# Penalty of the edges: the diagonal moved from TensorE's products into a constant block that VectorE multiplies by

## The chip, the cores and the metric

The kernel runs on one NeuronCore of a Trainium2 chip. The metric is the device time of one launch in microseconds (us). In the text TensorE is PE in the profile, VectorE is DVE, ScalarE is ACT, GpSimd is POOL, and SyncE is SP; PEld is TensorE's loading of weights, which overlaps its products. A "bank" is one of the accumulator banks into which TensorE writes.

## The reference

The input is a batch of 32 graphs with 256 nodes each: features x (32, 256, 128) in fp32 and an integer matrix adj (32, 256, 256) with entries 0 or 1, about 3% of them 1. Four graph layers follow each other, each behind a layer norm and a relu and each added to x. The change touches only the mask of the first layer, an attention with 8 heads:

```
eye = jnp.eye(N, dtype=bool)[None]
allowed = (adj > 0) | (jnp.swapaxes(adj, 1, 2) > 0) | eye
scores = jnp.einsum('bhqd,bhkd->bhqk', q * scale, k)
scores = jnp.where(allowed[:, None], scores, -jnp.inf)
attn = jax.nn.softmax(scores, axis=-1)
...
ff = jax.nn.relu(x @ W1.T + b1) @ W2.T + b2      # with two layer norms and residuals around it
```

So a pair of nodes is allowed if there is an edge in either direction, and each node may look at itself. Layers 2 and 4 are graph attentions of the usual kind (a logit of one node plus one of the other, leaky relu, mask by adj, softmax, weighted sum), layer 3 picks its score by the kind of edge. Their masks come from adj alone and do not change.

## The kernel before

A graph's 256 nodes are T = 2 tiles of P = 128 rows, one row a partition. The kernel is written engine by engine. On each engine small functions, one for a step of one graph (`Graph` holds its number k), are called in an order written out by hand: `beginning` fills the pipeline, `iteration` is run 24 times, and `ending` drains it. In an iteration `at(2)` is the graph that lies two behind the newest one, and some eleven graphs are in work at once. So each engine's order is fixed, and waits on semaphores tie the engines together. Rings of buffers let a step of one graph run ahead of the next step's reader.

The mask of a graph is made in four steps:
- `edges` (VectorE, L1460): edge_b = 1 where adj > 0, in bf16, 128x512 for the whole graph.
- `adj_both` (TensorE, L2170): sums in one bank for each of the two row tiles. The first product (L2179, 256 columns) copies edge_b through the identity; two products (L2181, 128 columns each) add its transpose; one more (L2183, 128 columns) adds the identity itself at the diagonal block. The sum is 0 just where a pair is not allowed.
- `penalty0` (VectorE, L1469): pen0 = -2^53 (MASKED) where the sum is 0, else 0. Being done frees the bank.
- pen0 is read by `max_chunk` (VectorE, L1501), which takes the row maxima of the masked scores, and by `turned_chunk` (TensorE, L2244), which adds it to the transposed scores ahead of the exponential on ScalarE (L863, result pT).

In the profile the banks of these steps are called small, pen0 is pen, and the identity is identb. `scores_chunk` is L2216; `turn` is L2112; `weigh_values` is L2261, and its result is copied by ScalarE to o_sb (L872). `rest_of_qk` is L1487, the layer norms' statistics are L1448 and L1457, y_rel is written at L815. `relations_back` (L1595) copies adj_b after a turned block.

Each function of the mask is called once for each graph: in the fill, `adj_both` of graphs 0, 1 and 2 stands in a row, and TensorE must wait for `penalty0` of one graph before it may write the same bank for the next. In the iterations `adj_both(at(2))` stands behind `weigh_values(at(5))` and in front of `turned_chunk(at(4), 0)`.

At the very start `first_weights` (VectorE, L1397) copies the turned weights Wqkv and Wo (wqkvT, woT) out of the banks; TensorE then forms a product with woT for the bias, and VectorE adds it (bo_all, L1409). wqkv_in holds Wqkv as it was loaded and is not read after TensorE has turned it.

## Time and profile before

| | |
|---|---|
| median of 3 executions | 865.57 us |
| lowest, highest | 865.51, 866.31 us |
| the profiled execution, its time | 866.3 us |
| its span in the trace | 864.5 us |
| mean granted clock of TensorE | 0.977 of full |
| busy: PE, DVE, ACT, POOL | 93%, 82%, 84%, 58% |

The span is cut here in 40 slices of 21.6 us; each digit is the busy share of a slice in tenths:

```profile
PE   3689999999999999999999999999999999998653
DVE  3676888889989999888989899988889998856532
ACT  1157799999999999999999999999999999998642
```

The first four or so slices are the fill, the last five the drain, and all between is the steady part. How the rest is read: a chain of waits follows the end of the program back, at each step to what released it; a row of it gives the start and the length of a piece in us. In a timeline a row gives start, length, engine, line, operation, output<-inputs, and in brackets how long the engine idled before it and what ended that.

### The profile page before, as it was taken

The numbers are of one execution on the slowest core, as the hardware profiler recorded it, in microseconds if no ns is written. First come the engines' busy times: TensorE is split into PE (matmuls) and PEld (weight loads), VectorE is DVE, ScalarE is ACT, GpSimd is POOL, SyncE is SP. The second block draws the span as 40 slices with busy tenths as digits, with TensorE's granted clock in tenths as the row PEclk, the third lists the DMA queues.
The fourth block names the chain that finished last, engine by engine and source line by source line (L and its number), as shares of the span: only waits on it lengthen the run. The fifth ranks groups of instructions, "written<-read, shape, count | busy, mean of one in ns | idle before, by whom it ended". The sixth has DMA issues, their size and how long they took to land.

```text
span 864.5 us, 23875 instructions
## 1 busy us (share of the span) xinstructions
PE 799.8 (93%) x6424; PEld 653.1 (76%) x6424; DVE 706.6 (82%) x3125; ACT 727.1 (84%) x1857; POOL 498.7 (58%) x1129
## 2 busy tenths in 40 slices
PE   3689999999999999999999999999999999998653
PEld 2456788888888888888888888888888888776442
DVE  3676888889989999888989899988889998856532
ACT  1157799999999999999999999999999999998642
POOL 3345666666666676666666666766666664445311
PEclk9999999999999999999999999999999999999785
DMA  4532332332333222232333322222323213000000
GB/s 104 147 100 77 75 65 71 63 81 82 80 82 74 63 76 68 65 78 65 81 81 81 82 64 77 73 69 64 78 67 93 69 57 75 2 8 8 7 7 12
DMA packets 91923, 57.66 MB, mean 67 GB/s; under 512 B 10896, under 2 KB 87696, under 8 KB 91792
## 3 DMA queue, kind: packets, MB, share of 16 engines
q1 hardware_dynamic: 90016, 55.29, 25.4%
q8 instruction: 54, 0.88, 0.5%
q10 hardware_dynamic: 1776, 0.85, 0.4%
q14 instruction: 77, 0.63, 0.3%
HBM read 39.07 MB, written 16.78 MB: 65 GB/s over the span
## 4 chain that ended last, share of the span: by engine, by line
PE 84%; DVE 5%; issue 5%; ACT 4%; POOL 1%; DMA 1%; SPq 0%; POOLq 0%; DVEq 0%; ACTq 0%
PE small L2112 13%; PE small L2387 10%; PE small L2306 7%; PE o_ps L2261 6%; PE small L2294 6%; PE small L2362 6%; PE s_ps L2216 6%; PE st_ps L2246 6%; PE st_ps L2244 6%; PE small L2193 4%; PE small L2320 3%; PE small L2363 3%; PE small L2203 2%; PE small L2283 2%; PE small L2179 1%
## 5 line engine op out<-in xcount | busy, mean ns | idle before, releaser
L1501 DVE CUSTOM_DVE_ANT_0 masked<-s_ps,pen 128x256 bf16<-128x256 f32 x512 | 191.3, 417 | 9.0 <-PE s_ps L2216 8.9
L863 ACT ACTIVATE pT<-st_ps 128x512 f32<-128x512 f32 x256 | 151.7, 613 | 18.7 <-PE st_ps L2246 18.5
L1617 DVE COPY_PREDICATED u_rel<-rel_is,small 128x512 f32<-128x512 uint16 x128 | 94.0, 735 | 21.1 <-PE small L2363 17.6
L2216 PE MATMUL s_ps<-ks,qs 96*128 96x256 bf16 x512 | 98.6, 278 | 1.1 <-DVE mx L1501 1.0
L2246 PE MATMUL st_ps<-qs,ks 98*128 98x256 bf16 x512 | 98.7, 273 | 0.0
L2244 PE MATMUL st_ps<-pen,identb 128*128 128x512 bf16 x256 | 97.8, 382 | 0.0
L2362 PE MATMUL small<-hT_rel,hTa 128*128 128x256 f32 x256 | 80.4, 396 | 1.0 <-ACT vals_gat L916 0.5
L2246 PEld LDWEIGHTS st_ps<-qs,ks 98*128 98x128 bf16 x512 | 50.6, 99 | 33.7 <-issue 0.8
L2387 PE MATMUL small<-vals_gat,prT_gat 128*128 128x129 f32 x512 | 72.7, 285 | 1.6 <-ACT prT_gat L975 1.6
L603 POOL TENSOR_TENSOR x<-u_elu,x 128x256 f32<-128x256 f32 x32 | 23.3, 728 | 82.4 <-DVE u_elu L1667 82.4
L2387 PEld LDWEIGHTS small<-vals_gat,prT_gat 128*128 128x128 f32 x512 | 63.2, 194 | 9.4 <-ACT prT_gat L975 8.6
L941 ACT ACTIVATE hTa<-hT_rel,rel_c 128x256 f32<-128x256 f32 x128 | 68.6, 543 | 0.1
L2294 PE MATMUL small<-x1T,w1T 128*128 128x256 f32 x256 | 67.7, 390 | 0.6 <-ACT u_gat L929 0.5
L964 ACT ACTIVATE pr_gat<-e_gat,nm_gat 128x256 f32<-128x256 f32 x128 | 61.7, 565 | 3.6 <-DVE nm_gat L1582 3.5
L2306 PE MATMUL small<-w2T,hid 128*128 128x128 f32 x512 | 64.5, 279 | 0.1
L2306 PEld LDWEIGHTS small<-w2T,hid 128*128 128x128 f32 x512 | 59.6, 192 | 4.4 <-ACT hid L906 3.9
L2261 PE MATMUL o_ps<-pT,v_aug 128*32 128x256 f32 x1024 | 61.9, 382 | 0.2 <-ACT pT L863 0.2
L2216 PEld LDWEIGHTS s_ps<-ks,qs 96*128 96x128 bf16 x512 | 49.7, 99 | 13.5 <-DVE mx L1501 4.6
L929 ACT ACTIVATE u_gat<-small,vals_gat 128x256 f32<-128x256 f32 x128 | 56.1, 512 | 4.0 <-PE small L2112 2.0
L815 ACT ACTIVATE y_ln<-r,shift_ln,rstd_ln 128x128 f32<-128x128 f32 x128 | 57.9, 517 | 1.9 <-POOL shift_ln L492 1.6
L815 ACT ACTIVATE y_gat<-x,shift_gat,rstd_gat 128x128 f32<-128x128 f32 x128 | 57.1, 509 | 2.2 <-POOL shift_gat L492 2.1
L906 ACT ACTIVATE hid<-small,b_c 128x256 f32<-128x256 f32 x128 | 55.4, 502 | 1.9 <-PE small L2294 1.7
(167 smaller groups left out, 2357.6 us busy)
## 6 DMA issues: line engine op xcount, KB each, us to landing
scratch_dram<-parts SPq DMA_DIRECT2D x32, 384.0 KB, 2.3
qs<-scratch_dram SPq DMA_DIRECT2D x192, 64.0 KB, 2.9
ks<-scratch_dram SPq DMA_DIRECT2D x192, 64.0 KB, 3.0
adj_i<-in_adj_dram SPq DMA_DIRECT2D x32, 256.0 KB, 3.4
x<-in_x_dram SPq DMA_DIRECT2D x32, 128.0 KB, 3.2
out_dram<-x SPq DMA_DIRECT2D x32, 128.0 KB, 1.9
hid<-in_L_gnn_W_dram ACTq DMA_DIRECT2D x2, 256.0 KB, 6.4
qs<-mT SPq DMA_DIRECT2D x32, 8.0 KB
```

The lines of the kernel that those rows point to most:

```text
L815: act.activation(dst[:, t], src[:, t], ACT.Identity if name in ("ln1", "ln2") else ACT.Relu, scale=rstd_t[name][:, v, t:t + 1], bias=shift ...
L863: act.activation(pT[:, n % R_PT], st_ps[:, s % 2], ACT.Exp, scale=QK_SCALE).then_inc(exp_done, 1)
L1501: ins = dve.tensor_tensor_reduce(masked[:, t, i], s_ps[:, t, i], pen0[:, g.place(R_PEN0), t], -1.0, -LOWEST, ALU.add, ALU.min, mx[:, g.pla ...
L2112: return pe.transpose(dst, src, ident[:])
L2216: ins = pe.matmul(s_ps[:, t, i], qs[0:MROW, vs, h0 + i, t * P:(t + 1) * P], ks[0:MROW, vs, h0 + i, :], start=True, stop=True, skip_group_c ...
L2244: pe.matmul(st_ps[:, s % 2], identb[:], mask, start=True, stop=False, skip_group_check=True)
L2246: ins = pe.matmul(st_ps[:, s % 2, i], ks[0:KROWS, vs, h0 + i, t * P:(t + 1) * P], qs[0:KROWS, vs, h0 + i, :], start=False, stop=True, skip ...
L2261: ins = pe.matmul(o_ps[32 * j:32 * j + 32, half], v_aug[:, g.place(R_V), t, 4 * half + j], pT[:, n % R_PT, j % 2], start=(t == 0), stop=(t ...
L2294: ins = pe.matmul(bank(use)[:, i * N:(i + 1) * N], w1T[:, 2 * b + i], x1T[:, g.place(2)], start=True, stop=True)
L2306: ins = pe.matmul(bank("ffn_out")[:, t * P:(t + 1) * P], hid[:, g.place(R_HID), f, t * P:(t + 1) * P], w2T[:, f], start=(f == 0), stop=(f ...
L2362: pe.matmul(bank(use)[:, 0:N], hTa[:, r, 0:P], h, start=True, stop=True)
L2387: ins = pe.matmul(bank(use)[:, t * N:t * N + 1 + D], prT_t[name][:, g.place(R_PRT), c, t * P:(t + 1) * P], v, start=(c == 0), stop=(c == T ...
```

## The change

The identity's product at the diagonal (L2183) is left out of `adj_both`; the last of the products that add the transpose now closes the sum. In place of the constant -2^53, `penalty0` multiplies the outcome of the comparison by a block `apart` that holds -2^53 everywhere and 0 at the diagonal. Its operation becomes scalar_tensor_tensor in place of tensor_scalar. `apart` lies in the first half of wqkv_in's place, as bf16, and is written once, at the start of VectorE's program: a fill of 128x512, and two operations of 128x128 that compare the identity with 0. `penalty0` of graph 0 waits for it.

```
--- before.py
+++ after.py
@@ -114,6 +114,7 @@
         ident = sb("ident", [P, P])
         minus_half = sb("minus_half", [P, T])
         wqkv_in = sb("wqkv_in", [P, 3, P])
+        apart = wqkv_in[:, 0:2].rearrange("p s n -> p (s n)").bitcast(BF16).rearrange("p (t n) -> p t n", t=T)
         wo_in = sb("wo_in", [P, P])
         g1w_in = sb("g1w_in", [P, P])
         g3w_in = sb("g3w_in", [P, P])
@@ -204,6 +205,7 @@
         second_loaded = sem("second_loaded")
         ident_zeroed = sem("ident_zeroed")
         ident_ready = sem("ident_ready")
+        apart_ready = sem("apart_ready")
         halves_ready = sem("halves_ready")
         wide_zeroed = sem("wide_zeroed")
         ones_ready = sem("ones_ready")
@@ -1405,6 +1407,13 @@
                                 .rearrange("p (s n) -> p s n", s=3))
                 dve.tensor_copy(woT[:], s_ps[:, 0].rearrange("p a n -> p (a n)")[:, 3 * P:4 * P])\
                     .then_inc(first_copied, 1)
+
+                dve.memset(apart, MASKED).then_inc(apart_ready, 1)
+                dve.wait_ge(apart_ready, 1)
+                dve.wait_ge(ident_ready, 2)
+                for t in range(T):
+                    dve.tensor_scalar(apart[:, t, t * P:(t + 1) * P], identb[:], 0.0, MASKED, ALU.is_equal, ALU.mult)\
+                        .then_inc(apart_ready, 1)
                 dve.wait_ge(bo_folded, 1)
                 dve.tensor_tensor(bo_all[:], o_ps[:, 0, 0:P], bo_b[:], ALU.add).then_inc(bo_ready, 1)
 
@@ -1472,8 +1481,11 @@
                 dve.wait_ge(filled["adj_both"], g.done())
                 if g.has(R_PEN0):
                     dve.wait_ge(st_filled, g.past(R_PEN0, 8))
-                dve.tensor_scalar(pen0[:, g.place(R_PEN0)], bank("adj_both")[:, :].rearrange("p (t n) -> p t n", t=T),
-                                  0.0, MASKED, ALU.is_equal, ALU.mult).then_inc(emptied["adj_both"], 1)
+                if not g.has(1):
+                    dve.wait_ge(apart_ready, 1 + T)
+                dve.scalar_tensor_tensor(pen0[:, g.place(R_PEN0)],
+                                         bank("adj_both")[:, :].rearrange("p (t n) -> p t n", t=T), 0.0, apart,
+                                         ALU.is_equal, ALU.mult).then_inc(emptied["adj_both"], 1)
 
             def rest_of_qk(g):
                 if g is None:
@@ -2178,10 +2190,8 @@
                     o = bank("adj_both")[:, t * N:(t + 1) * N]
                     pe.matmul(o, identb[:], e[:, t], start=(t == 0), stop=False, skip_group_check=True)
                     for c in range(T):
-                        pe.matmul(o[:, c * P:(c + 1) * P], e[:, c, t * P:(t + 1) * P], identb[:],
-                                  start=False, stop=False, skip_group_check=True)
-                    ins = pe.matmul(o[:, t * P:(t + 1) * P], identb[:], identb[:],
-                                    start=False, stop=True, skip_group_check=True)
+                        ins = pe.matmul(o[:, c * P:(c + 1) * P], e[:, c, t * P:(t + 1) * P], identb[:],
+                                        start=False, stop=(c == T - 1), skip_group_check=True)
                 ins.then_inc(filled["adj_both"], 1)
 
             def qk(g):
```

No instruction of another step changes its place. Two places show it. TensorE's order in an iteration, before; s_ps are the scores, o_ps the weighted values, st_ps the transposed scores, and small<-edge_b and small<-identb are the products of adj_both:

```order
L2387 MATMUL small<-y_rel,prT_rel 128x129 x4
L2261 MATMUL o_ps<-pT,v_aug 32x256 x16
L2179 MATMUL small<-edge_b,identb 128x256
L2181 MATMUL small<-identb,edge_b 128x128 x2
L2183 MATMUL small<-identb 128x128
L2179 MATMUL small<-edge_b,identb 128x256
L2181 MATMUL small<-identb,edge_b 128x128 x2
L2183 MATMUL small<-identb 128x128
L2244 MATMUL st_ps<-pen,identb 128x512
```

The same place of the changed kernel, whose lines are numbered some 10 to 12 higher:

```order
L2397 MATMUL small<-y_rel,prT_rel 128x129 x4
L2271 MATMUL o_ps<-pT,v_aug 32x256 x16
L2191 MATMUL small<-edge_b,identb 128x256
L2193 MATMUL small<-identb,edge_b 128x128 x2
L2191 MATMUL small<-edge_b,identb 128x256
L2193 MATMUL small<-identb,edge_b 128x128 x2
L2254 MATMUL st_ps<-pen,identb 128x512
```

Two products of 128 columns are gone, and the first product of the transposed scores follows six products in place of eight.

VectorE's order at the start of the program, before; bv_wide, wqkvT, woT and bo_all belong to first_weights, rest to rest_of_qk:

```order
L1402 TENSOR_SCALAR bv_wide<-bv_wide,bqkv_c 128x128
L1404 COPY wqkvT<-s_ps 128x384
L1406 COPY woT<-s_ps 128x128
L1409 TENSOR_TENSOR bo_all<-o_ps,bo_b 128x128
L1487 SCALAR_TENSOR_TENSOR rest<-small,bqkv_c,parts 128x256 x2
```

And in the changed kernel, where the block goes by the name of its place, wqkv_in:

```order
L1404 TENSOR_SCALAR bv_wide<-bv_wide,bqkv_c 128x128
L1406 COPY wqkvT<-s_ps 128x384
L1408 COPY woT<-s_ps 128x128
L1411 MEMSET wqkv_in 128x512
L1415 TENSOR_SCALAR wqkv_in<-identb 128x128 x2
L1418 TENSOR_TENSOR bo_all<-o_ps,bo_b 128x128
L1499 SCALAR_TENSOR_TENSOR rest<-small,bqkv_c,parts 128x256 x2
```

Three operations stand between woT and bo_all that were not there.

## Rows read from the trace of the kernel before

**Rows 1.** The page: busy us, share of the span, instructions.
```profile
PE 799.8 (93%) x6424; PEld 653.1 (76%) x6424; DVE 706.6 (82%) x3125; ACT 727.1 (84%) x1857; POOL 498.7 (58%) x1129
```

**Rows 2.** Stretches: length, busy PE, PEld, DVE, ACT, POOL, clock, DMA, GB/s.
```profile
400.00:550.00 150.00, 150.00 (x1277) 124.62 (x1275) 135.69 (x614) 140.36 (x362) 99.15 (x227) 1.00 0.30 72
...
800.00:864.00 64.00, 33.14 (x159) 26.29 (x157) 23.72 (x89) 29.00 (x71) 13.16 (x34) 0.70 0.03 9
```

**Rows 3.** The page: chain that ended last, by engine.
```profile
PE 84%; DVE 5%; issue 5%; ACT 4%; POOL 1%; DMA 1%; SPq 0%; POOLq 0%; DVEq 0%; ACTq 0%
```

**Rows 4.** Timeline of TensorE in an iteration: the products that go and their followers.
```profile
427.78 0.22 PE L2183 MATMUL small<-identb 128*128 128x128 bf16 x1
427.84 0.27 PE L2179 MATMUL small<-edge_b,identb 128*128 128x256 bf16 x1
...
428.06 0.22 PE L2183 MATMUL small<-identb 128*128 128x128 bf16 x1
428.11 0.38 PE L2244 MATMUL st_ps<-pen,identb 128*128 128x512 bf16 x1
```

**Rows 5.** Chain of waits in the fill: start us, us, what.
```profile
33.37 0.11 PE small L2183
...
33.90 0.12 PE small L2183
...
34.05 0.70 DVE pen L1475
```

**Rows 6.** Chain of waits about graph 3, end of the fill.
```profile
49.58 0.43 PE s_ps L2216 x2
...
50.73 0.22 PE s_ps L2216 x2
...
54.28 0.06 PE small L2183
```

**Rows 7.** Chain of waits about graphs 4 and 5.
```profile
74.64 0.61 ACT o_sb L872
...
95.63 0.49 ACT y_rel L815
```

**Rows 8.** Chain of waits: graph 6 and graph 29.
```profile
118.76 0.06 PE small L2183
...
665.81 0.06 PE small L2183
```

**Rows 9.** Chain of waits: graph 30 and graph 31.
```profile
690.96 0.66 DVE pen L1475
...
714.39 0.06 PE small L2183
```

**Rows 10.** Timeline of VectorE and ScalarE in one iteration, the rows with idling.
```profile
404.96 0.60 ACT L863 ACTIVATE pT<-st_ps 128x512 f32<-128x512 f32 x1 [0.47 <-PE st_ps L2246]
...
405.83 0.42 DVE L1501 CUSTOM_DVE_ANT_0 masked<-s_ps,pen 128x256 bf16<-128x256 f32 x1 [0.23 <-PE s_ps L2216]
...
419.44 0.23 DVE L1595 COPY adj_b<-small 128x128 bf16<-128x128 bf16 x1 [0.25 <-PE small L2343]
```

**Rows 11.** Groups by form: count | busy us, mean ns of one | idle before.
```profile
L1487 DVE SCALAR_TENSOR_TENSOR rest<-small,bqkv_c,parts 128x256 f32<-128x256 f32 x64 | 28.0, 480 | 11.5 <-ACT parts L843 9.3
L1475 DVE TENSOR_SCALAR pen<-small 128x512 bf16<-128x512 f32 x32 | 22.1, 690 | 4.0 <-PE small L2183 3.8 <-issue 0.2
L1645 DVE SCALAR_TENSOR_TENSOR x<-small,rr_rel,x 128x128 f32<-128x128 f32 x64 | 19.5, 347 | 1.1
...
L1415 DVE TENSOR_TENSOR ln1b_b<-ln1b_b,b_b 128x128 f32<-128x128 f32 x1 | 1.1, 1136 | 0.0
...
L1390 DVE MEMSET mneg<- 128x256 uint32 x1 | 0.3, 272 | 0.0
```

**Rows 12.** Timeline of VectorE at the start of the program.
```profile
13.41 0.29 DVE L1409 TENSOR_TENSOR bo_all<-o_ps,bo_b 128x128 f32<-128x128 f32 x1 [0.89 <-PE o_ps L2122]
17.25 0.88 DVE L1487 SCALAR_TENSOR_TENSOR rest<-small,bqkv_c,parts 128x256 f32<-128x256 f32 x2 [3.55 <-ACT parts L843]
```

More of the change, by code:

```diff
@@ L116, in gnn_kernel @@
         wqkv_in = sb("wqkv_in", [P, 3, P])
+        apart = wqkv_in[:, 0:2].rearrange("p s n -> p (s n)").bitcast(BF16).rearrange("p (t n) -> p t n", t=T)
         wo_in = sb("wo_in", [P, P])
@@ L206, in gnn_kernel @@
         ident_ready = sem("ident_ready")
+        apart_ready = sem("apart_ready")
         halves_ready = sem("halves_ready")
@@ L1407, in first_weights @@
                     .then_inc(first_copied, 1)
+                dve.memset(apart, MASKED).then_inc(apart_ready, 1)
+                dve.wait_ge(apart_ready, 1)
+                dve.wait_ge(ident_ready, 2)
+                for t in range(T):
+                    dve.tensor_scalar(apart[:, t, t * P:(t + 1) * P], identb[:], 0.0, MASKED, ALU.is_equal, ALU.mult)\
+                        .then_inc(apart_ready, 1)
                 dve.wait_ge(bo_folded, 1)
@@ L1474, in penalty0 @@
                     dve.wait_ge(st_filled, g.past(R_PEN0, 8))
-                dve.tensor_scalar(pen0[:, g.place(R_PEN0)], bank("adj_both")[:, :].rearrange("p (t n) -> p t n", t=T),
-                                  0.0, MASKED, ALU.is_equal, ALU.mult).then_inc(emptied["adj_both"], 1)
+                if not g.has(1):
+                    dve.wait_ge(apart_ready, 1 + T)
+                dve.scalar_tensor_tensor(pen0[:, g.place(R_PEN0)],
+                                         bank("adj_both")[:, :].rearrange("p (t n) -> p t n", t=T), 0.0, apart,
+                                         ALU.is_equal, ALU.mult).then_inc(emptied["adj_both"], 1)
             def rest_of_qk(g):
@@ L2180, in adj_both @@
                     for c in range(T):
-                        pe.matmul(o[:, c * P:(c + 1) * P], e[:, c, t * P:(t + 1) * P], identb[:],
-                                  start=False, stop=False, skip_group_check=True)
-                    ins = pe.matmul(o[:, t * P:(t + 1) * P], identb[:], identb[:],
-                                    start=False, stop=True, skip_group_check=True)
+                        ins = pe.matmul(o[:, c * P:(c + 1) * P], e[:, c, t * P:(t + 1) * P], identb[:],
+                                        start=False, stop=(c == T - 1), skip_group_check=True)
                 ins.then_inc(filled["adj_both"], 1)
```

## Prediction

> **What bounds the kernel now.** I read four views, in this order. First the busy shares: TensorE is busy for 93% of the span, ScalarE for 84%, VectorE for 82% [rows 1]. Second the table by stretches, because a share of the whole span mixes a fill, a steady part and a drain: from 400 to 550 us, in the steady part, TensorE has no free time, and beside it ScalarE is at 94% (140.36 of 150) and VectorE at 90% (135.69) [rows 2]. Third the chain of waits, which asks whether that full engine really sets the end: 84% of it is TensorE, 5% VectorE, 4% ScalarE [rows 3]. Fourth the same chain in the stretches in which the masks of a graph are made, because a product that goes is worth something only where it stands on that chain, and that is not everywhere.
>
> **What is removed.** For each of the 32 graphs two products of a 128-column identity go, 64 in all, each with its weight load. What one costs is not its busy time of 0.22 us, which overlaps its neighbours, but the step from its start to the next start: 427.78 to 427.84 and 428.06 to 428.11, so 0.06 + 0.05 = 0.11 us a graph [rows 4]. The chain has only products there and no weight load between them [rows 6, 8], so the loads hide nothing and are no second cost. In the fill TensorE runs at the lower of its two levels (1.2 GHz): there each of them is a piece of 0.11 or 0.12 on the chain, so 0.23 us for the first graph that counts and 0.22 for the second, whose two pieces are 0.11 each [rows 5] (the first graph stands there).
>
> Now graph by graph, by the chain. Counting from graph 0:
> - Graph 0: its products end long before VectorE, which is at the rest of q and k, can take them. Worth 0.
> - Graphs 1 and 2: the chain goes VectorE's mask, products, mask (34.05), products [rows 5]. Worth 0.23 + 0.22 = 0.45 us.
> - Graph 3: both products on the chain, at the upper level (2.4 GHz) already, a piece of 0.06 each [rows 6] (the first stands there). I take 0.11 us, the step of rows 4.
> - Graph 4: the chain leaves TensorE ahead of them for ScalarE's copy of the attention output (o_sb, 0.61 us from 74.64) and comes back behind it [rows 7]. The products run beside that copy. Worth 0.
> - Graph 5: the chain is on ScalarE's y_rel, 0.49 us from 95.63, which came behind GpSimd's work, and TensorE waits for it [rows 7]. Worth 0.
> - Graphs 6 to 29, 24 graphs in the steady part: on the chain in the first (118.76) and in the last (665.81), and so in those between, where TensorE has no gap [rows 2, 8]. 24 x 0.11 = 2.64 us.
> - Graph 30: the chain is on VectorE there, through the very operation that makes the mask, 0.66 at 690.96 [rows 9]. The products are worth 0 and that operation's growth counts.
> - Graph 31: on the chain (714.39) [rows 9]. 0.11 us.
>
> Together 0.45 + 0.11 + 2.64 + 0.11 = 3.31 us.
>
> Does the saving of a steady iteration survive the engines beside it? ScalarE is nearly full, and TensorE now and then waits for it. But ScalarE's run in an iteration is released, at 404.96, by the products that stand right behind the ones that go, after 0.47 us of idling [rows 10]. So its run starts 0.11 earlier, and 0.36 us of idling stay in hand against other releasers. That is why I count the whole 0.11.
>
> **What VectorE's operation costs.** The mask was a comparison and a product with a constant: 690 ns for 512 columns from the accumulator banks. It becomes a comparison and a product with a bf16 block. The trace has no such operation with 512 columns. The same form (scalar and tensor, first input in a bank) takes 347 at 128 columns and 480 at 256 [rows 11], so 133 ns for 128 more, 1.04 ns a column. From below: the old operation, whose 690 for 512 is what a fixed 157 and that rate give; with the old fixed part the new one costs +0. From above: 480 with 266 more is 746, +56 ns. I take the second, since 480 is the same form with a bf16 second input: +0.05 us a graph, 1.6 us over 32.
>
> The Trainium skill (VectorE: DVE Perf Modes, the tier table and the note above it) holds a two-tensor operation with a bank as operand to the plain rate, one result a cycle, and times such an operation of 512 fp32 elements at 691 ns. By that page the term would be +0 and the sum below 0.15 us larger; the rows of the STT form itself are above the page's figure, which is why I stay with them.
>
> Where does the +0.05 stand on the chain? For graphs 0 and 1, where TensorE waits for the mask before it may write the bank again: 0.10 us [rows 5]. For graph 30: 0.05. For the 24 steady graphs it is covered: after the mask and one pair of statistics VectorE idles 0.23 us for the scores, which start it at 405.83 [rows 10]. The scores now come 0.11 earlier and VectorE 0.05 later, which leaves 0.23 - 0.11 - 0.05 = 0.07. The cover is gone from +0.12 a graph on. Then VectorE's run of 13 us starts late, up to its next idling, 0.25 us at 419.44; beyond that TensorE waits.
>
> **What is added once.** Between the copy of woT and bo_all, VectorE gets a fill of 128x512 bf16 (the same bytes as the fill at L1390, 272 ns [rows 11]) and two 128x128 operations (the nearest row is bo_all itself, 0.29; below, nothing). So at most 0.27 + 0.58, some 0.85 us, and a hand-over. There VectorE idles 0.89 us for TensorE's o_ps [rows 12]. I count 0. Without that cover bo_all would be up to 0.9 late; the next on VectorE is its rest operation, which waited 3.55 us for ScalarE [rows 12], so even then nothing on the chain moves. The wait in front of the first mask is long fulfilled by then.
>
> **Sum.** 3.31 - 0.10 - 0.05 = 3.16 us less. The profiled execution took 866.3 us with a span of 864.5, so it would take 863.1; against the median of 865.57 that is 862.4 us. The profiled execution was the slowest of the three.
>
> **Rivals.**
> 1. *The time saved is waited for elsewhere.* ScalarE is at 94% in the steady part [rows 2], and a loop through it or through VectorE that does not pass the masks would keep the old period. Then only fill and end remain, 3.16 - 2.64 = 0.5, and the time is 865.1. Against it: both engines idle for TensorE right behind the masks [rows 10].
> 2. *TensorE's clock rises later.* In the fill the same pair of products takes 0.43 at 49.58 and 0.22 at 50.73 [rows 6], the step from 1.2 to 2.4 GHz. Ahead of it TensorE was at work on the scores with no gap in the chain, and the fill now has less of its work. If the step came 3.5 us later, just ahead of graph 3's product at 54.28, the 3.5 us of work since 50.73 would take double: +3.5, which leaves -3.16 + 3.5, no change, 865.9. It could also come earlier, and in the drain, where the granted clock was 0.70 [rows 2], the shift moves the falls and rises too. Against a large effect: three executions lie within 0.8 us. The Trainium skill (TensorE: Matmul & The Clock Gate, Part 1) says that the point of the rise depends on where the work lands and differs from run to run; by it this rival is noise that hits both kernels, and I keep 0.8 us for it in the range and a small chance for the full step.
> 3. *Slower: the block in SBUF makes the mask collide with GpSimd.* One operation of this trace did not take what its shape takes: 128x128 with both inputs in SBUF took 1136 ns, the like with one input in a bank 0.29 us [rows 11, 12]. I read the 0.84 more as a collision with GpSimd, which was at work beside it. The old mask read no SBUF, the new one does. If it met this in each graph, 0.84 - 0.12 - 0.25 = 0.47 us of each of 24 iterations would reach TensorE; if in half of them, 24 x 0.47 / 2 = 5.6 us, less the 3.16 saved: 2.5 slower, 868.0. It decides from a mean growth of about 0.48 a graph on (0.12 + 0.25 + the 0.11 saved). Against it: the 64 operations at L1487 also have one input in a bank and one in SBUF, and their mean of 480 leaves no room for such cases [rows 11].
>
> **How the numbers follow.** Forecast 0.78, rival 1 0.08, rival 2 0.08, rival 3 0.06. The forecast's own range: at the fast end every product counts, masks cost +0: 29 x 0.11 + 0.45 + 0.23 = 3.9, so 861.7, and 0.3 of clock and spread below: 861.4. At the slow end the mask costs +0.12 (the fill and graph 30 lose 0.36) and the clock 0.8: 3.31 - 0.36 - 0.8 = 2.15, so 863.4. To leave out no more than 2 in 10 I go part of the way to rivals 1 and 2: 861.4 to 864.4. A measurement of this kernel tells some 0.2%, 1.7 us, from no change. The forecast and a little of rival 2's other side give faster 0.80; rival 1 and rival 2 give same 0.14; rival 3 slower 0.06.
>
> **What would show it.** In the profile after: an iteration, 23.78 now ((665.81 - 118.76) / 23 [rows 8]), is 23.67; the mask takes 740 to 750 ns, with nothing far above; ScalarE still idles some 0.47 for the first chunk and VectorE under 0.1 where it idled 0.23; the new fill and its two operations end before o_ps does. The prediction is wrong if the iteration stays at 23.78, if the mask takes over 0.81 us, if the 0.22 pairs begin at another point by over a microsecond, or if graph 4's or 5's wait shrinks too, which would mean that I misread which event ends it.

## The result: 2.9 us less, and the profile after

| | before | after |
|---|---|---|
| time, median of 13 runs each | 866.84 us (864.90 to 867.79) | 864.02 us (862.48 to 865.21) |
| profiled execution | 866.3 us | 862.89 us |
| its span | 864.5 us | 861.1 us |
| mean granted clock of TensorE | 0.977 | 0.971 |

The ratio after to before is 0.9967, with a 95% interval of 0.9958 to 0.9975: 2.9 us less (2.2 to 3.6); the medians differ by 2.8. Forecast were 3.16 us less. The time was forecast at 862.4. Of the 1.6 us between that and 864.02, 1.3 come from the kernel before, whose median is 866.84 in these runs and was 865.57 in the three on which the forecast was built; 0.3 are the change's. So 864.02 lies inside the forecast's range, but only 0.4 from its slow end, and that owes something to luck: the range was laid around a time of the kernel before that was 1.3 too low.

The page of the changed kernel: first busy us, share of the span and instructions of each engine, then the chain that ended last, by engine.

```profile
PE 793.3 (92%) x6360; PEld 646.5 (75%) x6360; DVE 704.7 (82%) x3128; ACT 727.8 (85%) x1857; POOL 502.0 (58%) x1129
PE 85%; issue 4%; DVE 3%; ACT 3%; DMA 2%; POOL 2%; SPq 1%; POOLq 0%; DVEq 0%; ACTq 0%
```

The two mean granted clocks cannot be compared. In the trace of the kernel before the clock column reads 1.00 all through the fill, though its products step there at the lower level (0.11 us for 128 columns, [rows 5]); the trace of the changed kernel has the lower level on record.

TensorE has 64 products fewer (6424 in [rows 1]), VectorE 3 instructions more. VectorE's busy time went down, from 706.6 to 704.7, though its mask operation now reads a block: the first sign that the price I gave that operation is wrong. TensorE still makes up 85% of the chain, as before [rows 3].

The stretch of the steady part, changed kernel: length, then busy PE, PEld, DVE, ACT, POOL, clock, DMA share, GB/s.

```profile
400.00:550.00 150.00, 150.00 (x1271) 124.72 (x1264) 136.01 (x617) 141.34 (x366) 100.72 (x226) 1.00 0.29 70
```

TensorE still has no free time there, and ScalarE's 141.34 stands where 140.36 stood [rows 2]: the same work in a slightly shorter iteration.

The place of the change on TensorE, changed kernel: start us, duration, instruction.

```profile
401.62 0.28 PE L2191 MATMUL small<-edge_b,identb 128*128 128x256 bf16 x1
401.74 0.28 PE L2193 MATMUL small<-identb,edge_b 128*128 128x128 bf16 x2
401.85 0.27 PE L2191 MATMUL small<-edge_b,identb 128*128 128x256 bf16 x1
401.96 0.27 PE L2193 MATMUL small<-identb,edge_b 128*128 128x128 bf16 x2
402.07 0.38 PE L2254 MATMUL st_ps<-pen,identb 128*128 128x512 bf16 x1
```

The two single products of [rows 4] are gone, and the four that stay follow each other in steps of 0.11 or 0.12, with nothing put in the place of the others.

**Where the 3.4 us between the two spans lie.** I set marks at the same products in both traces and took the differences. A graph's mark is its first product into adj_both; the first mark is the program's first product for q and k.

| stretch | before | after | difference | forecast |
|---|---|---|---|---|
| start to first mark | 14.27 | 14.83 | +0.56 | 0 |
| first mark to graph 3 | 39.63 | 37.83 | -1.80 | -0.35 |
| graph 3 to graph 6 | 64.46 | 64.51 | +0.05 | -0.11 |
| graph 6 to graph 29, 23 iterations | 547.06 | 545.07 | -1.99 | -2.53 |
| graph 29 to graph 31 | 48.59 | 48.07 | -0.52 | -0.06 |
| graph 31 to the end | 150.49 | 150.79 | +0.30 | -0.11 |

The sum is -3.40, near the forecast, but it is not made of the forecast's pieces: the steady part gave less, the fill much more, and the first row lost something. The table of one pair of traces does not tell which of these belong to the change. Most of the experiments are there to separate them. (The forecast column splits 3.16 by the place of the marks.)

### The profile page after: what moved, and what is told of

It reads as the page before. It is cut to its first block, busy times and chain, and to the rows that moved or that the text cites. A ratio compares the mean times of both kernels' runs of the same rounds, so it can differ in the third digit from the quotient of the medians.

```text
span 861.1 us, 23752 instructions
## 1 busy us (share of the span) xinstructions
PE 793.3 (92%) x6360; PEld 646.5 (75%) x6360; DVE 704.7 (82%) x3128; ACT 727.8 (85%) x1857; POOL 502.0 (58%) x1129
## 4 chain that ended last, share of the span: by engine, by line
PE 85%; issue 4%; DVE 3%; ACT 3%; DMA 2%; POOL 2%; SPq 1%; POOLq 0%; DVEq 0%; ACTq 0%
PE small L2124 14%; PE small L2397 11%; PE small L2316 7%; PE o_ps L2271 7%; PE small L2372 6%; PE small L2304 6%; PE st_ps L2256 6%; PE st_ps L2254 6%; PE s_ps L2226 6%; PE small L2203 3%; PE small L2330 3%; PE small L2373 3%; PE small L2293 2%; PE small L2213 1%; PE small L2191 1%
```

## The experiments

**First: each half alone, the operation by itself, and the changed kernel again.** My theory was the forecast's: products -3.31, the operation's longer form +0.15. Its rivals were that VectorE's form costs nothing, and that time comes from the altered start.

pe_only, against the kernel before; VectorE keeps its old form:

```diff
-    pe.matmul(o[:, c * P:(c + 1) * P], e[:, c, t * P:(t + 1) * P], identb[:], start=False, stop=False, ...)
-ins = pe.matmul(o[:, t * P:(t + 1) * P], identb[:], identb[:], start=False, stop=True, ...)
+    ins = pe.matmul(o[:, c * P:(c + 1) * P], e[:, c, t * P:(t + 1) * P], identb[:],
+                    start=False, stop=(c == T - 1), ...)
```

> Only TensorE's part of the change: the 64 identity products go, VectorE keeps its old operation with the constant, so the diagonal is masked too wherever a node has no edge to itself (the output leaves that part of the mask out). Theory (the products are what is paid for): all of the gain is here, an iteration takes 23.69 us in place of 23.78, and the time is 0.3% (2 to 3.5 us) below the kernel before. Rival (VectorE's operation, 658 ns in place of 691, is what gave the gain): no change here, an iteration of 23.78.

Measured: 863.62 against 866.94 us, ratio 0.9962 (0.9950 to 0.9973).

dve_only, against the kernel before; the products stay:

```diff
+dve.memset(apart, MASKED) ... and the two 128x128 blocks of it, as in the change
-dve.tensor_scalar(pen0[...], bank("adj_both")..., 0.0, MASKED, ALU.is_equal, ALU.mult)
+dve.scalar_tensor_tensor(pen0[...], bank("adj_both")..., 0.0, apart, ALU.is_equal, ALU.mult)
```

> Only VectorE's part: the products at the diagonal stay, the mask is made by the new operation with the block. Theory: VectorE idles for TensorE behind the mask, so the 33 ns gained there are worth nothing: an iteration stays at 23.78 us and the time is within 0.1% of the kernel before; the mask takes 658 ns. Rival (VectorE paces): the iteration is 0.03 shorter or more, the time 1 us lower.

Measured: 866.97 against 866.94 us, ratio 1.0006 (0.9997 to 1.0015). The mask takes 692 ns, not the 658 expected.

after_again, the changed kernel as it is:

> The changed kernel again, for a second trace on another chip or another moment. Theory: the iteration is 23.69 us again, since it is set by the products; the start of graph 3's products against the first product of q and k is not the same as in the first trace, by a microsecond or more, since there TensorE's clock happened to be at its upper level from 33.3 us on for a few us. Rival (the fill's 1.2 us are the change's): graph 3's products stand again at 52.7 us or so.

Measured: 863.77 against 866.94 us, ratio 0.9963 (0.9948 to 0.9978).

These three settle the main question. The products alone give the whole gain, and VectorE's half alone neither gives nor costs anything that can be measured. Its interval reaches from 0.3 us less to 1.3 more, so the forecast's +0.15 lies inside it: the time cannot tell +0.15 from 0, only the operation's length can. In the steady part the usual iteration is 23.78 us before, 23.69 in the changed kernel, both times, and in pe_only, and 23.80 in dve_only.

bench, against the changed kernel: at the start of VectorE's program each form once, each waiting for the one ahead of it, with lengths 512, 256 and 128.

```diff
+for n in (512, 256, 128):
+    timed(tensor_scalar(flat, bank0, 0.0, MASKED, is_equal, mult))              # the old form
+    timed(scalar_tensor_tensor(flat, bank0, 0.0, apart, is_equal, mult))        # the new form
+    timed(scalar_tensor_tensor(wide, bank0, 0.0, apart, is_equal, mult))        # fp32 output
+    timed(scalar_tensor_tensor(wide, bank0, bqkv_c[:, 0:1], apart, add, subtract))  # scalar read from SBUF
+    timed(scalar_tensor_tensor(wide, bank0, 0.0, f32_in, is_equal, mult))       # fp32 second input
+    timed(tensor_tensor(flat, bank0, apart, mult))
+timed(memset(flat of 512 bf16, 0.0)); timed(memset(the same as fp32, 0.0))
```

> The changed kernel with some twenty operations of VectorE ahead of bo_all that only write into places not yet in use: from one accumulator bank, at 512, 256 and 128 columns, the old form (comparison and constant), the new form with bf16 output, with fp32 output, with a pointer scalar as in the rest operation, with an fp32 second input, and a plain two-tensor product; and two fills of the same bytes, as 512 bf16 and as 256 fp32. It says which property makes the mask 658 ns where the prediction had 746. Theory A (the pointer scalar costs a fixed part): with a constant the new form takes some 390 at 256 columns whatever the output type, with the pointer 480. Theory B (fp32 output costs it): constant with fp32 output takes 480 too. Both have one rate of 1.04 ns a column. For the fill: 485 as bf16, 272 as fp32.

The timeline of VectorE in bench: start us, duration, instruction.

```profile
14.09 0.69 DVE L1432 TENSOR_SCALAR masked<-s_ps 128x512 bf16<-128x512 f32 x1
14.82 0.69 DVE L1433 SCALAR_TENSOR_TENSOR masked<-s_ps,wqkv_in 128x512 bf16<-128x512 f32 x1
...
16.27 0.75 DVE L1437 SCALAR_TENSOR_TENSOR e_rel<-s_ps,bqkv_c,wqkv_in 128x512 f32<-128x512 f32 x1
...
18.96 0.42 DVE L1433 SCALAR_TENSOR_TENSOR masked<-s_ps,wqkv_in 128x256 bf16<-128x256 f32 x1
...
19.88 0.48 DVE L1437 SCALAR_TENSOR_TENSOR e_rel<-s_ps,bqkv_c,wqkv_in 128x256 f32<-128x256 f32 x1
...
22.30 0.35 DVE L1437 SCALAR_TENSOR_TENSOR e_rel<-s_ps,bqkv_c,wqkv_in 128x128 f32<-128x128 f32 x1
...
23.42 0.27 DVE L1442 MEMSET masked<- 128x256 uint32 x1
```

The old form and the new one take the same 0.69 us at 512 columns. Only the form at L1437, whose scalar is read from SBUF, is longer, by 0.06 at each length (0.75, 0.48 and, at 128, 0.35 against 0.29). At 256 it has the 480 ns of L1487 in [rows 11], the row from which I worked out the new operation, and L1487 too reads its scalar from bqkv_c. The other three variants took 0.69, 0.42 and 0.29. L1437 also has other operators, add and subtract, and no run has them with a constant. What speaks against the operators as the cause: L1645 of the kernel before (multiply and add, scalar from SBUF) takes 347 ns at 128 columns [rows 11] where L1437 takes 0.35. The fill of 512 bf16 with zero, for which 485 ns were expected, took 0.27 and is recorded as 256 uint32. (The kernel as a whole took 871.35 us in its one execution, with its added work in the fill.)

**Second: does the length or the wait of the mask ever matter, and how much of TensorE's work can go?** Two kernels lengthen VectorE's mask, one shortens TensorE's part further, one is a version that might beat both. All but the last ran once, so what counts of them is the iteration and not the time.

no_turned, against the changed kernel:

```diff
-pe.matmul(o, identb[:], e[:, t], start=(t == 0), stop=False, ...)
-for c in range(T):
-    ins = pe.matmul(o[:, c * P:(c + 1) * P], e[:, c, t * P:(t + 1) * P], identb[:], ...)
+ins = pe.matmul(o, identb[:], e[:, t], start=(t == 0), stop=True, ...)
```

> The changed kernel with the four products that add the transpose left out as well (the mask then lacks the edges in the other direction). It continues the series: 1280 columns of mask products a graph before, 1024 after the change, 512 here. Theory (every column of TensorE's stands on the path, ScalarE and VectorE have idling in hand): the iteration falls by another 0.16 to 0.22 us, from 23.69 to 23.47 to 23.53. Rival (a loop through ScalarE or VectorE that does not pass the masks takes over, for which the 0.093 in place of 0.111 us of the change were a first sign): it stops at 23.6 or above, and ScalarE's idling ahead of the first chunk is gone.

Measured: 859.15 us, the kernel before beside it 866.29. The iterations alternate between 23.47 and 23.55, about 23.53 in the mean: 512 columns less than the changed kernel, at the step of [rows 4] 0.21 us, brought 0.16. Neither ScalarE's idling ahead of its first chunk nor VectorE's ahead of the scores, which the changed kernel still has, is there any more.

pen_twice and pen_thrice, against the changed kernel: the same mask operation two and three times, each waiting for the one ahead of it.

```diff
+for i in range(1):                 # 2 in pen_thrice
+    mask().then_inc(again, 1)
+    dve.wait_ge(again, ...)
 mask().then_inc(emptied["adj_both"], 1)
```

> The changed kernel with the mask made twice, by the same operation with a wait between: VectorE is some 0.70 us a graph longer. The prediction said that VectorE's growth costs nothing up to +0.12 and reaches TensorE from +0.37 on. With the idling of the changed kernel (0.17 ahead of the scores, 0.24 to 0.38 at the turned block) that makes 0.15 to 0.3 us an iteration: 23.85 to 24.0. Rival (VectorE, at 90% of the steady part, has far more room, since only single waits of others hang on it): the iteration stays at 23.69 to 23.75. Other rival (VectorE paces already): 24.3 or more.

> The same with the mask made three times: 1.4 us a graph more. By the prediction's reckoning all beyond 0.55 reaches the iteration: 24.5, that is +0.85, and from pen_twice to here each added 0.7 us counts in full. Rival (more room): the step from pen_twice to here is well under 0.7.

Measured: 877.45 us and 899.01 us, with an iteration of 24.02 and 24.75. The timeline of VectorE and TensorE in pen_twice, and from its table of waits over 300 to 500 us the wait that came new (us, count, longest):

```profile
410.53 1.39 DVE L1488 SCALAR_TENSOR_TENSOR pen<-small,wqkv_in 128x512 bf16<-128x512 f32 x2
...
413.32 0.42 DVE L1557 TENSOR_TENSOR ctx_n<-small,den_r 128x256 f32<-128x256 f32 x1
...
413.89 0.41 PE L2130 MATMUL small<-ident,ctx_n 128*128 128x128 f32 x2 [0.22 <-DVE ctx_n L1557]
...
PE small L2130 <- DVE ctx_n L1557: 2.5, 8, 1.0
```

A mask of 1.39 instead of 0.66 us is 0.73 more and costs the iteration 0.33; another one costs 0.73, in full. So the cover of VectorE in the changed kernel is about 0.40 us an iteration. The forecast had 0.12 and then 0.25 more, 0.37 up to the point from which TensorE waits. The size is near, the place is not: what TensorE waits for is ctx_n, the attention output, not the adjacency block at 419.44 in [rows 10]. Both iterations came out longer than expected, 24.02 against 23.85 to 24.0 and 24.75 against 24.5.

via_penalty, against the kernel before. It also takes out the products that copy the block in its own direction: VectorE's edges operation writes the penalty itself (MASKED where there is no edge), and the mask multiplies the turned products' test by that.

```diff
-dve.tensor_scalar(edge_b[...], adj_b[...], 0.0, None, ALU.is_gt)
+dve.tensor_scalar(edge_b[...], adj_b[...], 0.0, MASKED, ALU.is_le, ALU.mult)
-dve.tensor_scalar(pen0[...], bank("adj_both")..., 0.0, MASKED, ALU.is_equal, ALU.mult)
+dve.scalar_tensor_tensor(pen0[...], bank("adj_both")..., 0.0, edge_b[...], ALU.is_equal, ALU.mult)
-pe.matmul(o, identb[:], e[:, t], start=(t == 0), stop=False, ...)
 for c in range(T):
-    pe.matmul(o[... c], e[:, c, t * P:(t + 1) * P], identb[:], start=False, stop=False, ...)
-ins = pe.matmul(o[... t], identb[:], identb[:], start=False, stop=True, ...)
+    ins = pe.matmul(o[... c], e[:, c, t * P:(t + 1) * P], identb[:], start=True, stop=(c != t))  # e is adj_b
+    if c == t:
+        ins = pe.matmul(o[... c], identb[:], identb[:], start=False, stop=True)
```

> A version meant to be better: VectorE's first operation writes the penalty of the graph's own edges (-2^53 where adj is not above 0) in place of the edges, TensorE turns adj itself and adds the identity, and does not copy the edges; the mask is (turned adj plus identity is 0) times that penalty, by the new operation. No constant block and nothing added at the start. 768 columns of mask products a graph in place of 1024. Theory: another 0.09 to 0.11 us an iteration, 23.59, and some 2.5 us below the changed kernel: 0.6% below the kernel before, 861.5 us or so. Rival (TensorE's saving is used up, ScalarE paces): 23.65 or above and no more than 1 us below the changed kernel. VectorE's operations keep their lengths (0.29 and 0.66 to 0.69).

Measured: 860.47 us (858.96 to 860.93) against 866.29, ratio 0.9924 (0.9910 to 0.9938). That is faster than the changed kernel too: its 0.9967 (0.9958 to 0.9975) lies outside. TensorE in via_penalty:

```profile
400.14 0.23 PE L2183 MATMUL small<-identb,adj_b 128*128 128x128 bf16 x1
400.21 0.22 PE L2186 MATMUL small<-identb 128*128 128x128 bf16 x1
400.26 0.33 PE L2183 MATMUL small<-identb,adj_b 128*128 128x128 bf16 x3
400.43 0.22 PE L2186 MATMUL small<-identb 128*128 128x128 bf16 x1
400.49 0.38 PE L2246 MATMUL st_ps<-pen,identb 128*128 128x512 bf16 x1
```

From the first product to the scores it takes 0.35 us where the changed kernel takes 0.45 (401.62 to 402.07) and the one before 0.56 (the four products that stay and [rows 4]). The identity product is back here, since the test of the edges must again be non-zero on the diagonal, and it is two 128-column products against two of 256. By columns of TensorE in a graph's block the iterations are: 1280 columns, 23.78 us; 1024, 23.69; 768, 23.57 (via_penalty); 512, 23.53 (no_turned). The first two steps give 0.09 and 0.12, the last only 0.04. (via_penalty is not the others with fewer columns alone: its first operation on VectorE has another form too.)

**Third: what moved in the fill and at the end.** The first trace of the changed kernel had -1.80 up to graph 3, the second only -0.52, and both had about -0.5 between graphs 29 and 31. My theory by now was that the first is the clock and the second VectorE's stops that the trace gives no releaser for. padded adds three tiny fills to VectorE's program of the kernel before and nothing else; first_three leaves the identity products of graphs 0, 1 and 2 out and keeps all others.

```diff
 dve.memset(mneg[:], 0.0)
+for i in range(3):
+    dve.memset(pad[:, i], 0.0)         # 4 elements each
```

> The kernel before with three more fills of 128x4 at the very start of VectorE's program, and nothing else: as many instructions on VectorE as the change adds. In the traces VectorE stands still a few times without a releaser, 0.2 to 0.33 us each. Before, one of them is at 699.59 ahead of u_rel, on the chain, and TensorE waits 0.32 behind it; with the block's three instructions it is not there, and one ahead of u_rel at 385 to 388 makes one iteration 0.16 longer. Theory (the number of VectorE's instructions ahead decides where these stops fall): here too, without any other part of the change, one iteration (graph 17 to 18) is 0.15 longer than the 23.78 of the others, and from graph 29's products to graph 31's it takes 48.1 to 48.3 in place of 48.59. Rival (the block or the new operation does it): both places as before.

```diff
+if g.has(3):
+    ins = pe.matmul(o[:, t * P:(t + 1) * P], identb[:], identb[:], start=False, stop=True, ...)
```

> The kernel before with the identity products left out for graphs 0, 1 and 2 alone (their masks lack the diagonal). It weighs the fill apart. Theory: from the first product of q and k to graph 3's products 39.1 us in place of 39.63 (0.45 to 0.55 less, as the two traces without the identity had where the clock stayed low), the iterations stay at 23.78. Rival (the fill waits for the stacked q and k of graph 1 anyway): 39.6, no gain.

Measured: 864.74 us and 866.70 us, the kernel before beside them 866.58, one execution each. The stretches, as in the table above:

| stretch | before | padded | first_three | after_again | pe_only | dve_only |
|---|---|---|---|---|---|---|
| start to first mark | 14.27 | 14.38 | 14.34 | 14.76 | 14.30 | 14.32 |
| first mark to graph 3 | 39.63 | 38.32 | 39.25 | 39.11 | 39.11 | 39.70 |
| graph 3 to graph 6 | 64.46 | 64.46 | 64.52 | 64.50 | 64.51 | 64.51 |
| graph 6 to graph 29 | 547.06 | 547.15 | 547.46 | 545.04 | 544.88 | 547.59 |
| graph 29 to graph 31 | 48.59 | 48.23 | 48.59 | 48.08 | 48.59 | 48.24 |
| graph 31 to the end | 150.49 | 150.39 | 150.74 | 150.46 | 151.89 | 150.90 |

padded, in which no product and no mask is altered, reached graph 3 1.31 us earlier, and has 0.36 less from graph 29 to 31. So neither -1.80 in the fill nor the whole -0.52 near the end of the changed kernel's first trace may be put down to its products. first_three, in which only the fill's products are gone, has -0.38 in the fill. Up to that mark pe_only leaves out the same products, and has -0.52: the two lie on either side of the 0.45 that the forecast gave them, and the 0.14 between them is spread between traces. The iterations of first_three were expected at 23.78 and are 23.80.

The last row is as restless. pe_only needs 151.89 from graph 31 on, 1.4 us more than the kernel before, which hides most of its gain in that one trace (its span is 863.3, and that execution was the slowest of its seven). From 780 to 790 us its granted clock was 0.83, where the kernel before had 1.00.

## Why the forecast was near, step by step

**TensorE sets the pace: right.** pe_only shows it, and where TensorE's work is made shorter still the time goes on falling.

**The steady graphs, 24 x 0.11 = 2.64: the mechanism right, the size a little large.** Over the 23 iterations between the marks it was 1.99 in the changed kernel's first trace, 2.02 in the second and 2.18 in pe_only, where 2.53 was forecast. Two things took the difference. In pe_only every iteration is 23.69, a saving of 0.09 and not 0.11. Right behind the products all of TensorE's later starts are 0.11 earlier, as forecast; by the iteration's end it is 0.093, on VectorE and ScalarE too. What takes the 0.018 I have not found. And one iteration of the changed kernel, between graphs 17 and 18, is 23.85 us: 0.16 lost at once. It is a stop of VectorE, and the trace names no releaser for it. The same place in the changed kernel's two traces, the second being after_again's:

```profile
385.69 1.55 DVE L1629 COPY_PREDICATED u_rel<-rel_is,small 128x512 f32<-128x512 uint16 x2 [0.20 <-issue]
```

```profile
386.88 1.56 DVE L1629 COPY_PREDICATED u_rel<-rel_is,small 128x512 f32<-128x512 uint16 x2 [0.19 <-issue]
```

**ScalarE and VectorE still wait for TensorE: right.** The changed kernel, operations of ScalarE and VectorE at the head of two iterations, with their idling in brackets:

```profile
331.48 0.60 ACT L865 ACTIVATE pT<-st_ps 128x512 f32<-128x512 f32 x1 [0.36 <-PE st_ps L2256]
332.36 0.42 DVE L1513 CUSTOM_DVE_ANT_0 masked<-s_ps,pen 128x256 bf16<-128x256 f32 x1 [0.16 <-PE s_ps L2226]
...
378.86 0.60 ACT L865 ACTIVATE pT<-st_ps 128x512 f32<-128x512 f32 x1 [0.18 <-PE st_ps L2256]
379.73 0.42 DVE L1513 CUSTOM_DVE_ANT_0 masked<-s_ps,pen 128x256 bf16<-128x256 f32 x1 [0.18 <-PE s_ps L2226]
```

ScalarE idled 0.47 and VectorE 0.23 in the iteration of [rows 10]. Now it is 0.36 or 0.18 and 0.16 or 0.18. The cover differs from one iteration to another, which one row of one iteration doesn't show, but it is never used up. With the old 0.23 and the 0.11 saved, VectorE would idle 0.12; it idles 0.16 and 0.18, which fits a mask that got shorter, not longer. The two sizes that the forecast named, 0.47 and under 0.1, did not come.

**The mask at 740 to 750 ns, +0.15 us in all: wrong.** Here is the operation in the changed kernel, all 32: shortest, median and longest in ns.

```profile
L1486 DVE SCALAR_TENSOR_TENSOR pen<-small,wqkv_in x32: 656/658/693, 32.6 to 711.0; 128x512 bf16<-128x512 f32 x32
```

The step that failed is the choice between the two bounds. I had +0 from the old operation and +56 ns from the row at 256 columns, and took the second because it was the same form. It was not the same in what matters: its scalar comes from SBUF, and in bench the forms with a scalar from SBUF, and only they, carry the 0.06. A term of the right size is +0. The Trainium skill (VectorE: DVE Perf Modes, the note above the tier table) has 691 ns for a two-tensor operation at 512 fp32 elements. By it the term is +0, and bench's 0.69 for a two-tensor product from a bank agrees.

There is even a gain in the trace that neither bound had, and it is not the form's. With the identity products gone the old form is shorter as well, and with them kept the new form is as long as before. pe_only:

```profile
L1475 DVE TENSOR_SCALAR pen<-small x32: 656/658/692, 32.0 to 712.0; 128x512 bf16<-128x512 f32 x32
```

dve_only:

```profile
L1486 DVE SCALAR_TENSOR_TENSOR pen<-small,wqkv_in x32: 658/692/692, 32.1 to 715.1; 128x512 bf16<-128x512 f32 x32
```

The 33 ns are the difference between a mask that has to wait and one that does not. One mask of the kernel before, one of the changed kernel, and the two of one graph in pen_twice:

```profile
428.31 0.69 DVE L1475 TENSOR_SCALAR pen<-small 128x512 bf16<-128x512 f32 x1
```

```profile
402.36 0.66 DVE L1486 SCALAR_TENSOR_TENSOR pen<-small,wqkv_in 128x512 bf16<-128x512 f32 x1
```

```profile
410.53 0.66 DVE L1488 SCALAR_TENSOR_TENSOR pen<-small,wqkv_in 128x512 bf16<-128x512 f32 x1
...
411.22 0.69 DVE L1488 SCALAR_TENSOR_TENSOR pen<-small,wqkv_in 128x512 bf16<-128x512 f32 x1
```

In the kernel before the last product ends at 428.28 [rows 4] and the mask starts 0.03 behind it: TensorE held it back. In the changed kernel the last product ends at 402.23 and the mask starts 0.13 behind it, so it found its bank ready. In pen_twice the second mask waits for the first, and it is the one with 0.69. It holds within one kernel too: the mask at 690.96 [rows 9], whose products had ended at 690.51, took 0.66. So the gain belongs to the products that went, by way of the wait; bench, where every operation waits for the one ahead of it, has 0.69 for both forms. What the engine does in the 0.03 us, no run tells.

**The added block, hidden: right, with one wrong figure in it.** VectorE at the start of the changed kernel's program:

```profile
12.80 0.28 DVE L1408 COPY woT<-s_ps 128x128 f32<-128x128 f32 x1
13.14 0.48 DVE L1411 MEMSET wqkv_in<- 128x512 bf16 x1
13.66 0.29 DVE L1415 TENSOR_SCALAR wqkv_in<-identb 128x128 bf16<-128x128 bf16 x2
13.96 0.29 DVE L1418 TENSOR_TENSOR bo_all<-o_ps,bo_b 128x128 f32<-128x128 f32 x1
```

The fill took 0.48 and not the 0.27 of L1390 in [rows 11]. That row is a fill with zero, recorded as 256 uint32, and so is bench's zero fill of 512 bf16 (0.27); the fill with a value is recorded as 512 bf16. The two blocks, put at up to 0.58, took 0.29 together, so the whole is 0.82, where 0.85 was forecast and 0.89 was free [rows 12]. Two misses cancelled. bo_all no longer waits for o_ps and nothing on the chain moved by it: dve_only, which has the same block, begins its first mark at 14.32. The +0.56 at the start of the changed kernel is another thing. Its first weights arrived later (VectorE's operation on bv_wide started at 11.09, in dve_only at 10.58), which shows in both traces of the changed kernel, 11.02 in the second.

**The fill, 0.45 less 0.10: the 0.45 right, the 0.10 not seen, under something larger.** first_three has -0.38, and pe_only and after_again -0.52. The -1.80 of the changed kernel's first trace is the clock. Here is TensorE in graph 1 there:

```profile
33.32 0.28 PE L2191 MATMUL small<-edge_b,identb 128*128 128x256 bf16 x1 [1.58 <-DVE pen L1486]
33.44 0.28 PE L2193 MATMUL small<-identb,edge_b 128*128 128x128 bf16 x2
```

And at the same place of after_again, the same kernel:

```profile
33.25 0.39 PE L2191 MATMUL small<-edge_b,identb 128*128 128x256 bf16 x1 [1.59 <-DVE pen L1486]
33.43 0.42 PE L2193 MATMUL small<-identb,edge_b 128*128 128x128 bf16 x2
```

Steps of 0.11 for 256 columns are the upper level, 2.4 GHz, and 0.18 to 0.21 near the lower, 1.2 GHz. The granted clock says the same. From 33 to 39 us, the changed kernel's first trace and after_again (length, busy PE, PEld, DVE, ACT, POOL, clock, DMA share, GB/s):

```profile
33.00:39.00 6.00, 3.65 (x30) 2.30 (x30) 4.99 (x23) 1.32 (x4) 5.01 (x10) 1.00 0.49 148
```

```profile
33.00:39.00 6.00, 4.52 (x24) 2.97 (x24) 3.82 (x17) 1.15 (x3) 4.59 (x9) 0.50 0.48 149
```

In the first trace TensorE had the upper level over this stretch, behind a stop of 1.58 us, and for part of the time from 42 to 48 us again (0.78); in the second, behind the same stop, it had 0.50 in both. padded had the upper level for part of it too (0.81 from 33 to 36 us), in a kernel with the old products. The Trainium skill (TensorE: Matmul & The Clock Gate, Part 1) says that the point of the rise depends on where the work lands and differs from run to run; the two traces of one kernel agree. The prediction had called itself wrong if the rise came at another point by over a microsecond: in the first trace it did, in the second it stood where it had stood before, within a microsecond. So rival 2 was real, but not as the price of the change: 0.8 us were kept for it, 1.3 is the most seen in the fill, and it came here as a gain. The gain did not come through in full either: in the first trace graph 1's scores waited 0.58 us at 45.70 for a transfer of ks.

**Graphs 4 and 5, worth 0: right. Graph 3, worth 0.11: wrong.** From graph 3's mark to graph 6's it is 64.46 before, and between 64.50 and 64.52 in pe_only and both traces of the changed kernel, as it is in dve_only and first_three, which keep graph 3's products. The traces show where graph 3's 0.11 went: it was gone within a microsecond, in the very next wait of TensorE. The weighted values (o_ps) need ScalarE's exponential (pT). The kernel before:

```profile
53.62 1.08 ACT L863 ACTIVATE pT<-st_ps 128x512 f32<-128x512 f32 x2
...
54.45 0.38 PE L2216 MATMUL s_ps<-ks,qs 96*128 96x256 bf16 x2
...
54.77 1.93 PE L2261 MATMUL o_ps<-pT,v_aug 128*32 128x256 f32 x32
```

And pe_only:

```profile
53.14 1.09 ACT L863 ACTIVATE pT<-st_ps 128x512 f32<-128x512 f32 x2
...
53.85 0.38 PE L2214 MATMUL s_ps<-ks,qs 96*128 96x256 bf16 x2
...
54.28 1.93 PE L2259 MATMUL o_ps<-pT,v_aug 128*32 128x256 f32 x32
```

Graph 3's mark is at 53.90 and at 53.41. The scores start 0.55 behind it before and 0.44 here, which is the 0.11. But o_ps starts 0.87 behind the mark in both, some 0.06 after pT is ready. In [rows 6] the chain ran through the products because they ended a little later than that wait, not because nothing else stood beside them. A product on the chain saves time only up to the next wait, and the chain alone doesn't show how near that is.

**The end, 0.17 less 0.05: the sum hid a stop that I had read past.** In pe_only, where all these products are gone, graph 29 to 31 takes 48.59 as before. The forecast had 0 for graph 30 there, and that holds, but also 0.11 for graph 29's products, and that did not come through either. For graph 31 no trace can say: the row behind it moves by 1.5 us from trace to trace. What the changed kernel has less from graph 29 to 31, 0.52, it shares for the greater part with dve_only (-0.35) and padded (-0.36), which keep all products. The kernel before, VectorE and TensorE at that place:

```profile
699.59 1.55 DVE L1617 COPY_PREDICATED u_rel<-rel_is,small 128x512 f32<-128x512 uint16 x2 [0.33 <-issue]
...
700.38 0.43 PE L2112 MATMUL small<-ident,vals_gat 128*128 128x128 f32 x2 [0.32 <-DVE u_rel L1617]
```

VectorE stops 0.33 us without a releaser and TensorE waits 0.32 for it. Without added instructions it is there, in this trace and in pe_only and first_three; with three more instructions in its program, whichever they are, it is gone, while another appears in the middle. In padded, where an iteration of 23.91 us marks it:

```profile
387.70 0.74 DVE L1620 COPY_PREDICATED u_rel<-rel_is,small 128x512 f32<-128x512 uint16 x1 [0.46 <-DVE u_rel L1620]
```

So the stops go with the place of the instructions in VectorE's program and not with the block or the new operation. Their net effect on the changed kernel is small: about -0.4 at the end and +0.16 in the middle. Why VectorE stops there, no row tells.

**The rivals.** Rival 1 (the time saved is waited for elsewhere) doesn't hold at this dose but does at a larger one: the last 256 columns of no_turned bring 0.04 of 0.11, with VectorE's and ScalarE's idling used up. Rival 2 is told above. Rival 3 (a collision of the mask with GpSimd) is nowhere: the longest of 32 masks is 693 ns.

**What stays open.** The 0.018 us an iteration that vanish; why a mask that waited is 33 ns longer; what VectorE's stops are; and differences of 0.02 in the iteration between traces whose products are the same (23.78 in before and padded, 23.80 in dve_only and first_three), which are as large as the 0.018.

## What to carry to other kernels

On an engine that is never idle in the steady part a small product is worth the step between starts, not its busy time, and then a little less: check with one kernel that has only that half of the change. For an operation that the trace doesn't have, look at what its nearest row reads (a scalar from memory, a zero value) before taking its form as the likeness. And before a difference in the fill or the drain is put down to a change, take the trace twice, or shift the program by a few empty instructions: here the fill moved by up to 1.3 us and the drain by up to 1.5, each about half of what the change was worth.

## What the runs showed of the hardware that I had not expected

- A scalar_tensor_tensor on VectorE that reads its scalar from SBUF took 0.06 us longer than one with a constant, at 128, 256 and 512 columns alike (0.35, 0.48, 0.75 against 0.29, 0.42, 0.69). Its operators differed too; the rows with other operators speak against them as the cause.
- A fill of 512 bf16 with a value takes 0.48 us, with zero, recorded as 256 uint32, 0.27.
- The same operation on VectorE is some 33 ns longer when it had to wait for its start: the mask took 690 to 692 ns where it began right behind TensorE's last product or behind another operation that it waited for, and 656 to 659 where it was free to start, in either form.
- VectorE stops for 0.19 to 0.33 us without a releaser at one or two places in the program (in padded for 0.46, put down to its own operation ahead), and three instructions added at its start move them.
- Two executions of one kernel can have TensorE at different levels of its clock over 6 us of the fill (granted 1.00 and 0.50 from 33 to 39 us), behind the same idling of 1.58 and 1.59 us.
